# A macaron block on one core: wide products for the inner bias, last rows on VectorE, packed tables, and a reordered start of the experts

## The diff under test

In the first sort the inner bias comes from eight products of 512 columns with an 8-column operand per expert (`shift_of`), six ahead of the place products and two behind, and then four transposes; w1 is scaled at the end of the sort. VectorE norms the last eight tiles of rows. The one-hot tables have the tile index innermost and compare against a stored bf16 table of numbers, which ScalarE writes in the setup. A row carries eight factors, alpha at its expert and zero elsewhere (138 numbers for 132), and the expert stage picks one. The fills of k_op go to GpSimd in the sort. In the expert stage the first product stands behind two transposes, not three, and ScalarE's fills stand behind the last tile's work. Cut to its core:

```diff
-ROW = D + 4
-ALPHA, SLOPE, SHIFT, EXPERT = D, D + 1, D + 2, D + 3
+ROW = D + 2 + E
+SLOPE, SHIFT, ALPHAS = D, D + 1, D + 2
...
-            for k_op in sh.k_op[0:2]:
-                nc.vector.memset(k_op[:], 1.0).then_inc(dve_fill, 1)
-
             nc.vector.memset(sh.keep[:], 1.0).then_inc(dve_fill, 1)
-            dve.wait_ge(dve_fill, 7)
+            dve.wait_ge(dve_fill, 5)
...
+            dve.wait_ge(sh.const_ready, 3)
+            one_of = sh.em8[:].rearrange("p (e o) -> p e o", o=1).to_broadcast([P, E, E])
+            other = sh.em8[:].rearrange("p (o e) -> p o e", o=1).to_broadcast([P, E, E])
+            link(nc.vector.tensor_tensor(sh.shift_of[:], one_of, other, ALU.is_equal))
+            link(nc.vector.tensor_tensor(sh.shift_of[:], sh.shift_of[:],
+                                         sh.cgbT[:, 2 * E:3 * E].rearrange("p (o e) -> p o e", o=1).to_broadcast([P, E, E]),
+                                         ALU.mult))
+
+        @blk.scalar
+        def _(act):
+
+            act.wait_ge(sh.const_ready, 2)
+            nc.scalar.activation(sh.number[:], sh.row128[:].rearrange("p (q o) -> p q o", o=1).to_broadcast([P, P, NT]),
+                                 ACT.Copy).then_inc(number_ready, 1)
+            act.wait_ge(number_ready, 1)
...
+        at_lo = sb("at_lo", [P, P, NT], BF16)
+        at_hi = sb("at_hi", [P, 3, NT, NT], BF16)
+        LO_PARTS = 2
+        LT = NT // LO_PARTS
...
-            link(nc.vector.tensor_reduce(sh.rows[:, :, EXPERT], cand[:], axis=AX.X, op=ALU.min))
-            nc.vector.tensor_tensor(onehot[:], cand[:], over_e(sh.rows[:, :, EXPERT]), ALU.is_equal) \
-              .then_inc(onehot_ready, 1)
+            link(nc.vector.tensor_reduce(cmin[:], cand[:], axis=AX.X, op=ALU.min))
+            nc.vector.tensor_tensor(onehot[:], cand[:], over_e(cmin[:]), ALU.is_equal).then_inc(onehot_ready, 1)
...
+            dve.wait_ge(exp_ready, 1)
+            link(nc.vector.tensor_scalar(ex[:], sh.exp_mx[:], 2.0, 2.0, ALU.mult, ALU.add))
+            link(nc.vector.reciprocal(alpha[:], ex[:]))
+            dve.wait_ge(onehot_ready, 1)
+            nc.vector.tensor_tensor(sh.rows[:, :, ALPHAS:ALPHAS + E], onehot[:], over_e(alpha[:]), ALU.mult) \
+              .then_inc(alpha_ready, 1)
...
-            nc.vector.tensor_tensor(at_hi[:, :, 0, :], sh.tile_id[:].rearrange("p (o n) -> p o n", o=1)
-                                    .to_broadcast([P, NT, NT]),
-                                    hi[:].rearrange("p (t o) -> p t o", o=1).to_broadcast([P, NT, NT]),
-                                    ALU.is_equal).then_inc(hi_ready, 1)
+            over_s = lambda x: x.rearrange("p (o t) -> p o t", o=1).to_broadcast([P, NT, NT])
+            nc.vector.tensor_tensor(at_hi[:, 0, :, :], sh.number[:, 0:NT, :], over_s(hi[:]), ALU.is_equal).then_inc(hi_ready, 1)
             dve.wait_ge(hi_ready, 1)
-            nc.vector.tensor_tensor(at_hi[:, :, 1, :], at_hi[:, :, 0, :],
-                                    sh.tile_id[:].rearrange("p (t o) -> p t o", o=1)
-                                    .to_broadcast([P, NT, NT]), ALU.mult).then_inc(hi_ready, 1)
-            for c in range(NCHUNK):
-                nc.vector.tensor_tensor(at_lo[:, chunk(c), :], sh.row128[:].rearrange("p (o n) -> p o n", o=1)
-                                        .to_broadcast([P, CT, P]),
-                                        lo[:, chunk(c)].rearrange("p (t o) -> p t o", o=1)
-                                        .to_broadcast([P, CT, P]), ALU.is_equal).then_inc(lo_ready, 1)
-                if c == 0:
-
-                    dve.wait_ge(exp_ready, 1)
-                    nc.vector.tensor_scalar(ex[:], sh.exp_mx[:], 2.0, 2.0, ALU.mult, ALU.add).then_inc(ex_ready, 1)
-                if c == 1:
-                    dve.wait_ge(ex_ready, 1)
-                    nc.vector.reciprocal(sh.rows[:, :, ALPHA], ex[:]).then_inc(alpha_ready, 1)
-
+            nc.vector.tensor_tensor(at_hi[:, 1, :, :], at_hi[:, 0, :, :], over_s(sh.tile_id[:]), ALU.mult).then_inc(hi_ready, 1)
+            for c in range(LO_PARTS):
+                at = slice(LT * c, LT * (c + 1))
+                nc.vector.tensor_tensor(at_lo[:, :, at], sh.number[:, :, at], lo[:, at].rearrange("p (o t) -> p o t", o=1)
+                                        .to_broadcast([P, P, LT]), ALU.is_equal).then_inc(lo_ready, 1)
+            dve.wait_ge(scale_ready, NCHUNK)
+            for t in range(CT * (NCHUNK - 1), NT):
+                ins = nc.vector.tensor_scalar(sh.rows[:, t, 0:D], sh.x[:, t, :], both[:, t:t + 1], norm.shift[:, t:t + 1],
+                                              ALU.mult, ALU.add)
+            ins.then_inc(last_rows, 1)
...
+            else:
+
+                for i in range(E):
+                    dve.wait_ge(inner_done, i + 1)
+                    nc.vector.tensor_scalar(sh.w1[:, i, :], sh.w1[:, i, :], sh.cgbT[:, E + i:E + i + 1], None, ALU.mult) \
+                      .then_inc(sh.scaled, 1)
...
+            if f == 0:
+                for k_op in sh.k_op[0:2]:
+                    ins = nc.gpsimd.memset(k_op[:], 1.0)
+                link(ins)
...
                 rows(1)
-                act.wait_ge(b1_ps, 1)
-                nc.scalar.activation(sh.b1T[:].rearrange("p c e -> p e c"), ps_b1[:, 0:E * FC]
-                                     .rearrange("p (e c) -> p e c", c=FC), ACT.Copy).then_inc(b1_ready, 1)
-                act.wait_ge(b1_ready, 1)
             else:
                 rows(2)
             act.wait_ge(hi_ready, 1)
-            nc.scalar.activation(at_hi[:, :, 2, :], at_hi[:, :, 0, :], ACT.Copy, scale=sh.part_id[:]) \
+            nc.scalar.activation(at_hi[:, 2, :, :], at_hi[:, 0, :, :], ACT.Copy, scale=sh.part_id[:]) \
               .then_inc(hi_parts, 1)
             if f == 0:
                 rows(2)
-            rows(3)
+                act.wait_ge(inner_done, E)
+                nc.scalar.activation(bias_rows[:], ps_bias[0:E, :], ACT.Copy).then_inc(bias_ready, 1)
+                act.wait_ge(bias_ps, 1)
+                nc.scalar.activation(sh.b1T[:].rearrange("p c e -> p (c e)"), ps_biasT[:, 0:FC * E], ACT.Copy) \
+                  .then_inc(bias_ready, 1)
+                act.wait_ge(bias_ready, 2)
...
-                sp.wait_ge(xn_ready, c + 1)
+                sp.wait_ge(*((last_rows, 1) if c == NCHUNK - 1 else (xn_ready, c + 1)))
...
+            def shifted(experts):
+
+                for e in experts:
+                    nc.tensor.matmul(ps_bias[0:E, :], sh.shift_of[:, e, :], sh.w1[:, e, :], start=False,
+                                     stop=(e == E - 1)).then_inc(inner_done, 1)
+            EARLY = 6
             if f == 0:
-
                 pe.wait_ge(sh.inner_loads, 16 * INNER_LOADS)
-                nc.tensor.matmul(ps_b1[:, 0:E * FC], sh.b1rows[:], sh.ident[0:E * FC, 0:E * FC], start=True, stop=False)
-                for e in range(E):
-                    for c in range(FC):
-                        ins = nc.tensor.matmul(ps_b1[:, e * FC + c:e * FC + c + 1], sh.w1[:, e, c * P:(c + 1) * P],
-                                               sh.cgbT[:, 2 * E + e:2 * E + e + 1], start=False,
-                                               stop=(e == E - 1 and c == FC - 1))
-                ins.then_inc(b1_ps, 1)
+                nc.tensor.matmul(ps_bias[0:E, :], sh.ident[0:E, 0:E], sh.b1rows[:], start=True, stop=False)
+                shifted(range(EARLY))
             pe.wait_ge(hi_ready, 2)
             pe.wait_ge(hi_parts, 1)
             for t in range(NT):
-                if t % CT == 0:
-                    pe.wait_ge(lo_ready, t // CT + 1)
-                ins = nc.tensor.matmul(invp[:, 0:2 * NT], at_lo[:, t, :],
-                                       at_hi[:, t, 1:3, :].rearrange("p a s -> p (a s)"),
+                if t % LT == 0:
+                    pe.wait_ge(lo_ready, t // LT + 1)
+                ins = nc.tensor.matmul(invp[:, 0:2 * NT], at_lo[:, :, t],
+                                       at_hi[:, 1:3, :, t:t + 1].rearrange("p a s o -> p (a s o)"),
                                        start=(t == 0), stop=(t == NT - 1))
             ins.then_inc(inverse_ready, 1)
+            if f == 0:
+                shifted(range(EARLY, E))
+                pe.wait_ge(bias_ready, 1)
+                for c in range(FC):
+                    ins = nc.tensor.transpose(ps_biasT[:, c * E:(c + 1) * E], bias_rows[:, c * P:(c + 1) * P],
+                                              sh.ident[0:E, 0:E])
+                ins.then_inc(bias_ps, 1)
...
-                nc.scalar.activation(sh.mask_qk[0:P // 2, :, :], sh.before[0:P // 2, :].rearrange("p (o q) -> p o q", o=1)
-                                     .to_broadcast([P // 2, 4, P]), ACT.Copy, scale=BIG).then_inc(mask_ready, 1)
-                fill_outputs(nc, serial(act, Steps(act_step)), sh)
-            for i in range(3):
-                transposed(i)
-            for p in range(2):
-                low_hidden(p)
```

(87 more changed lines are left out.)

3 lines of the change are left out of this document (removed).

## The program it belongs to

```python
x = x + 0.5 * ffn_ref(_layernorm(x), ...)     # x: 4 x 1024 tokens of 128
x = x + attn_ref(_layernorm(x), ...)          # 16 heads of 8, causal
x = x + 0.5 * ffn_ref(_layernorm(x), ...)

def ffn_ref(input_features, centroids, ln_g, ln_b, w1, b1, w2, b2):   # E, D, F = 8, 128, 512
    aff = x @ centroids.T
    eid = argmax(aff, axis=-1)
    alpha = sigmoid(sum(x * centroids[eid], axis=-1))
    xn = (x - mu) * rsqrt(var + EPS)
    xln = xn * ln_g[eid] + ln_b[eid]
    for e in range(E):
        h = relu(xln @ w1[e] + b1[e])
        ffn = ffn + onehot[:, e:e + 1] * (h @ w2[e] + b2[e])
    return x + alpha * ffn
```

## Where the time went without the edit

| What | Before |
| --- | --- |
| median of three runs | 763.36 us (763.01 to 765.93) |
| the profiled execution, its span | 764.0 us, 762.3 us |
| first sort, to the start of its experts | about 8.0 to 47.3 us |
| second sort, first store issued, first gather | 656.0 us, 664.3 us |
| granted clock, 0 to 20, 20 to 40, 40 to 60, 60 to 80 us | 1.00, 0.56, 0.50, 1.00 |
| granted clock, 640 to 660, 660 to 680, 680 to 700 us | 0.59, 0.64, 1.00 |
| L520, 64 matmul instructions with one column | 13.8 us busy |
| L337, table of low places, 4 of 128x1024 | 1.22 us each |
| L676, masked factor, x78 | 0.26 us each |
| L707 and L717, one pair's instructions at full clock | 1.06 to 1.15 us and 1.06 us |

### Profiler output for the unedited kernel

How to read it: one execution, slowest core, us unless ns; L and a number is a source line. 1 busy time by engine, 2 the same in 40 slices (tenths; PEclk the granted TensorE clock), 3 DMA queues, 4 the chain that set the end, 5 groups by cost and what they waited for, 6 DMA issues and landing times. The chain is left out here.

```text
span 762.3 us, 18811 instructions
## 1 busy us (share of the span) xinstructions
PE 653.1 (86%) x5879; PEld 384.7 (50%) x5879; DVE 572.7 (75%) x1374; ACT 482.1 (63%) x888; POOL 334.9 (44%) x535
## 2 busy tenths in 40 slices
PE   5729999467399999999999999999999876189996
PEld 3729888345133444344443444444443254079885
DVE  7745656376498999999999999999999118546555
ACT  4456553079108778887788778787788846346541
POOL 5737764359512332324232342323322217577744
PEclk9559999879558999999999999999999998589999
DMA  8536544226501111111011100111010000366541
GB/s 266 172 118 204 179 158 143 71 91 195 188 14 47 33 33 30 47 46 33 24 39 47 46 24 26 46 46 41 25 30 4 2 1 2 133 191 182 176 141 62
DMA packets 42532, 63.98 MB, mean 84 GB/s; under 512 B 8939, under 2 KB 20451, under 8 KB 42438
## 3 DMA queue, kind: packets, MB, share of 16 engines
q1 hardware_dynamic: 38342, 54.26, 21.8%
q0 software_dynamic: 4096, 8.53, 4.4%
HBM read 27.03 MB, written 15.22 MB: 55 GB/s over the span
## 5 line engine op out<-in xcount | busy, mean ns | idle before, releaser
L1190 DVE TENSOR_REDUCE block_max<-psum 128x4 f32<-128x512 f32 x576 | 360.2, 684 | 17.3 <-PE psum L1241 7.4
L1149 ACT ACTIVATE a_probs<-psum 128x1024 f32<-128x1024 f32 (+1 forms) x320 | 285.3, 940 | 50.9 <-PE psum L1271 46.0
L1241 PE MATMUL psum<-k_op,q_op 64*128 64x128 bf16 (+2 forms) x1280 | 179.3, 272 | 15.2 <-PEq L744 12.2
L1106 POOL TENSOR_SCALAR_AFFINE_SELECT a_probs<-a_probs 128x512 f32<-128x512 f32 x128 | 80.1, 636 | 247.3 <-ACT a_probs L1149 247.2
L1241 PEld LDWEIGHTS psum<-k_op,q_op 64*128 64x128 bf16 x1280 | 81.0, 96 | 155.1 <-DVE block_max L1190 126.0
L1296 PE MATMUL psum<-a_probs,v_aug 128*32 128x512 f32 (+3 forms) x1536 | 156.5, 500 | 2.3 <-ACT a_probs L1149 1.1
L1271 PE MATMUL psum<-q_op,k_op 64*128 64x512 bf16 (+3 forms) x768 | 131.7, 331 | 3.4 <-ACT a_probs L1149 2.0
L619 ACT ACTIVATE e_hT<-psum,b1T 128x128 f32<-128x128 f32 x156 | 48.7, 363 | 83.5 <-PE psum L707 82.7
L707 PE MATMUL psum<-y_sb,e_w 128*128 (+1 forms) x624 | 91.5, 293 | 8.0 <-DVE e_hT L651 3.1
L651 DVE TENSOR_SCALAR e_hT<-psum,b1T 128x128 f32<-128x128 f32 x156 | 47.5, 346 | 63.3 <-PE psum L707 51.4
L707 PEld LDWEIGHTS psum<-y_sb,e_w 128*128 128x128 f32 x624 | 79.0, 199 | 19.3 <-issue 16.8
(11 more groups left out here) (150 smaller groups left out, 701.4 us busy)
## 6 DMA issues: line engine op xcount, KB each, us to landing
e_w<-w_sb SPq DMA_DIRECT2D x78, 256.0 KB, 2.7
row_dram<-att_sb SPq DMA_DIRECT2D x8, 528.0 KB, 3.4
q_dram<-q_parts SPq DMA_DIRECT2D x8, 384.0 KB, 2.9
k_dram<-q_parts SPq DMA_DIRECT2D x8, 384.0 KB, 3.5
q_op<-q_dram SPq DMA_DIRECT2D x32, 96.0 KB
k_op<-k_dram SPq DMA_DIRECT2D x96, 32.0 KB
q_op<-q_dram SPq DMA_DIRECT2D x96, 32.0 KB
k_op<-k_dram SPq DMA_DIRECT2D x32, 96.0 KB
```

The source lines that it names most:

```text
L1106: nc.gpsimd.affine_select(out=block, in_=block, compare_op=ALU.is_ge, fill=0.0, base=0, pattern=[[0, 2], [0, 2], [1, P]], channel_multipli ...
L1149: nc.scalar.activation(probs[u % 2][:, pair, :, cols], scores[pair].rearrange("p (h q) -> p h q", q=QW)[:, :, cols], ACT.Exp, scale=SCALE) ...
L1190: nc.vector.tensor_reduce(places(ring[i][1]), ring_bank[i % NBANK].rearrange("p (a q) -> p a q", q=P), axis=AX.X, op=ALU.max).then_inc(rin ...
L1241: ins = nc.tensor.matmul(bank[:, col:col + width * P], q_op[g][rows, h // 2, t * P:(t + 1) * P], k_op[g][rows, h // 2, j * P:(j + width) * ...
```

## Expected

Sorts and experts follow one another, so time saved at a sort's end stays saved; TensorE bounds the pair loop. First sort 4.2 + second sort 0.7 + expert starts 2.7 + 0.5 = 8.1 us, hence 755.3 us, range 751.0 to 759.5.

## Measured

New time over old: 0.9715, so faster.

The changed kernel takes 742.42 us (741.12 to 742.84) where the kernel before takes 763.49; the ratio is 0.9715 with a 95% interval of 0.9691 to 0.9739. The profiled execution took 741.12 us, with a span of 739.4 us beside the 762.3 us of before.

The account below looks back on a forecast made before the run.

Parts of the forecast that it names:

- The pair loop is bounded by TensorE, so the masked factor gives nothing there: Loop over pairs: TensorE sets the time, so taking the masked factor from VectorE gives perhaps 0.3 us at the two ends.
- the computed address: Pair loop: picking the factor holds VectorE's sequencer, 0.2 us for each of 78 pairs, 15.6 us, kernel 771; slower 0.04.
- The first sort: Bias wait leaves the rows, all four stores go at 34 to 35 us, first gather at about 43.9: minus 4.2 us.
- the fills that went to GpSimd: First sort: GpSimd up to 1 us late behind its new fills, counted within the first gather at about 43.9.
- The second sort: Stores wait for GpSimd too; shorter VectorE tables disturb it less, minus 1 us, less 0.3 for longer rows: 0.7.
- shorter tables: Second sort: shorter table operations on VectorE should disturb GpSimd less, an estimated minus 1 us.
- The start behind two transposes: Start of the experts: first products no longer wait for the third tile; about 1.5 us in first layer, 1.2 in second.
- The setup: Setup before the first sort: changes by 0.3 us at most.
- The sum's 0.5 us: Last term of the sum, 0.5 us; the text gives setup 0.3 at most and pair loop's ends perhaps 0.3.
- half clock: First sort: the wide bias products, even at half clock, and the scaling should end before the first gather at about 43.9.

## Looking back

### Why the prediction was wrong

**Main cause of the measured outcome.** 21.1 us went, and two parts of the change carry nearly two thirds: the wide bias products in the first sort, and the eight factors in the loop over pairs. With the narrow bias products put back alone, the changed kernel took 749.3 us, 6.8 more: they held ScalarE, through it the place products and the third chunk of rows, and so the stores that end the first sort. With the eight factors put alone into the kernel before, it took 757.6 us for 764.1, 6.5 less: the masking operation with its address instructions goes out of VectorE's queue, which paces the pairs. Behind these come the packed tables (746.4 us with the comparands back in f32, 4.0 more; the comparands are the numbers that the one-hot tables are compared against), the two starts of the experts (1.3 and 0.9 us between first gather and first sum, by the timelines), the order of alpha, the row factor, and the ranks (744.0 us with alpha's three operations behind the tables, 1.6 more, with overlapping intervals) and the setup (1.1 us by the timelines). The last rows on VectorE gave nothing (742.8 us with them back on ScalarE). These figures need not add up: each part was moved alone, and some act through the same wait.

**"The pair loop is bounded by TensorE, so the masked factor gives nothing there" failed.** In each layer the sums of the 39 pairs, from first to last, took 82.15 and 80.67 us before and 77.85 and 78.04 after, 6.9 us less together. TensorE looked full, busy for 20.00 of the 20 us from 60 to 80, as its ends are modelled. But the steps between sums there were constant at 2.05 to 2.07 us, which is VectorE's own round: two operations on its half of the hidden layer (the relu) 0.61, masked factor, bias sum, gap 0.24, row sum 0.35, gap 0.48 for loading the expert's number and setting addresses. An engine with 12.35 of the same 20 us busy set the pace, as its queue had no slack. Without the masking operation the round is 1.98, on the same work of TensorE; 0.07 us in each of 76 steps makes about 5 of the 6.9 us. Most of the rest comes from a slower pace (2.3 us before, 2.26 after) that sets in later: there VectorE's load of the expert's number takes 0.58 us for 0.30, in 39 pairs before and 24 after. The prediction's rival for a slower kernel, the computed address, is real but small: it lengthens one gap from 0.24 to 0.34 us, and the operation that goes is worth more. With a 128x1 copy of the factor put in ahead of the bias sum, so that its address is set while the hidden halves still run, the kernel took 737.9 us, 4.5 less than the changed one, with 9 such long loads.

**The first sort: right mechanism, undersized.** Forecast was a wait for the bias that goes, all four stores at 34 to 35 us, and 8.3 us from there, so a first gather at 43.9, 4.2 us earlier. It came at 39.91, 8.2 us earlier, of which 1.1 are the setup's. The cost of the stores was right (8.18 us, with nothing to be seen of the longer rows). Their start was not: the first went at 31.73. GpSimd's five operations on the rows' numbers were taken at the 4.6 us of before, and took 1.8, since they now run behind the tables, which end sooner, and not beside them; with the comparands in f32 they began 2.2 us later. It is the 4.6 us that the sum had wrong here. And the fills that went to GpSimd, taken as up to 1 us of delay, took 3.55 us in time that GpSimd had idle.

**The second sort: right wait, half of the reason, undersized.** Forecast was a gain of 0.7 us, 1 from less disturbance of GpSimd less 0.3 for longer rows; measured 5.0. Of that, 1.6 us are the clock's dip at its start, which the changed kernel's profiled execution did not have. The remaining 3.4 come from the five GpSimd operations, 6.36 us before and 1.63 after. They were expected to be shortened by faster tables; in fact they missed the tables, because alpha's three operations, ahead of the ranks, hold the tables back by 1.7 us. With alpha behind the tables they took 3.94 us. The first store came 4.7 us earlier, but the first gather only 3.4, because the last store then waits for the last rows on VectorE, at 640.84 us, 5.7 us behind the first store. ScalarE would have been no quicker: with these rows back on it the last store went only 0.2 us earlier.

The Trainium skill, page "GPSIMD Engine Reference", section "1. Specifications", says that GpSimd's SBUF interfaces are shared with VectorE, with contention when VectorE's instruction has two SBUF inputs or runs in a two-port mode. The traces agree: beside two-input table operations GpSimd's took 0.65 to 2.08 us, and without one beside them mostly 0.2 to 0.4. That one mostly ends when the other ends is what the traces add.

**Tables.** The prediction named shorter tables and gave no figure. A table of 1024 elements a partition went from 1.22 to 0.69 us, one of 2048 takes 1.19, and 2.26 with its comparand in f32. The Trainium skill, page "VectorE: DVE Perf Modes", section "The perf-mode tier table (the rule you actually need)", has 1224 ns for a two-tensor operation on 2048 bf16 elements in SBUF and 2293 ns in fp32; the traces agree, with 1.19 us and, for one operand of two in f32, 2.26.

**The starts and the setup.** The start behind two transposes was taken at 1.5 and 1.2 us, and gave 1.26 and 0.94. The setup was taken at 0.3 at most and gave 1.10: the two fills of k_op, 1.76 us each, stood in VectorE's queue ahead of the centring and now do not; ScalarE's table of numbers (3.62 us, to 6.39) ends the setup instead. The sum's 0.5 us stood for the setup and the ends of the loops, and its text bounds them only (0.3 at most, perhaps 0.3).

**Chances.** Faster, at 0.86, was right, and by the waits that it named in the sorts, not by luck. The range was too narrow for what was estimated: the loop's 6.9 us alone would have carried 755.3 below its lower end of 751.0, and so would the 5.5 us that the two sorts gave beyond their terms (7.05 and 3.4 for 4.2 and 0.7).

### What to carry to other kernels

Where steps of a loop repeat to a hundredth of a microsecond, look for the engine whose queue has no slack, and count its register and address instructions, with their measured lengths, and the gaps they leave, not its busy share; set addresses while an earlier operation still runs, not between two operations that depend on each other. Before pricing a short GpSimd operation, see which VectorE operation runs beside it: its measured length may be the other's. And where one wait holds a stage, work out the next thing that holds it by its own duration without the old neighbours, since both move.

### What the runs showed of the hardware that was not expected

- A VectorE operation more in a loop made it faster: 742.4 to 737.9 us with a 128x1 copy in each of 78 pairs.
- The pair loop has two paces, 1.98 and 2.26 us (2.06 and 2.3 before). In the slower one VectorE's load of the expert's number takes 0.58 us for 0.30, beside TensorE's first product, and TensorE waits for VectorE's half of the hidden layer. In the first layer it sets in about where TensorE's first product has come to start 0.25 us behind that half: at 83.0 us before and at 95.6 after. With the copy, where VectorE's round is shortest (1.96), that is only at 118.6, too late for it. Why the load takes longer beside the product stays open.
- TensorE's clock during the bias products, by the windows of the kernel before and then of the changed one (length; busy time of PE, PEld, DVE, ACT, POOL; granted clock; DMA share; GB/s):

```profile
...
22.00:30.00 8.00, 8.00 (x38) 7.74 (x37) 7.39 (x15) 3.19 (x8) 7.29 (x10) 0.52 0.66 167
```

```profile
...
22.00:26.00 4.00, 4.00 (x6) 0.51 (x5) 3.71 (x12) 2.52 (x7) 3.59 (x7) 0.59 0.99 298
26.00:30.00 4.00, 4.00 (x12) 1.03 (x11) 3.83 (x5) 1.97 (x4) 3.70 (x4) 0.98 0.32 38
```

  With one-column products, TensorE counted as busy all through 22 to 30 us and the grant was at the level of 1.2 GHz (0.52 of 2.4). With 512-column products it was at 0.59 in the first 4 us and at 0.98, the level of 2.4 GHz, in the next, and instructions came every 0.43 us for 0.86. With the narrow products alone put back into the changed kernel it was 0.50 in all of 22 to 36 us. The last four wide instructions, behind the place products, took 3.21 us together, with 0.58 granted from 33.6 to 36.9. The prediction had allowed for half clock, which was so for a part of them.
